# Attention loops written out, and one of two position copies moved from VectorE to ScalarE

**Trace summary.** How to read it: one execution, slowest core, us unless ns; L and a number is a source line. 1 busy time by engine, 2 the same in 40 slices (tenths; PEclk the granted TensorE clock), 3 DMA queues, 4 the chain that set the end, 5 groups by cost and what they waited for, 6 DMA issues and landing times.

```text
span 1541.0 us, 43208 instructions
## 1 busy us (share of the span) xinstructions
PE 1397.5 (91%) x10823; PEld 1148.9 (75%) x10823; DVE 1062.9 (69%) x4483; ACT 908.7 (59%) x2864; POOL 753.2 (49%) x1520
## 2 busy tenths in 40 slices
PE   2564999999999999999999999899999999999997
PEld 1233787878777787778999999677777777777776
DVE  4686887878878787872212211688888888888876
ACT  1131776767667676665445444566666666666664
POOL 0331666667666666660000000466666666666655
PEclk8695999999999999999999999899999999999999
DMA  9775666666666666645666665766666666666652
GB/s 284 275 245 179 193 180 176 178 175 181 178 178 177 174 181 171 181 141 168 206 207 196 206 210 158 201 180 178 176 164 178 164 178 179 172 179 174 178 158 68
DMA packets 441363, 282.15 MB, mean 183 GB/s; under 512 B 18666, under 2 KB 415508, under 8 KB 441236
## 3 DMA queue, kind: packets, MB, share of 16 engines
q1 hardware_dynamic: 433044, 264.12, 59.4%
q0 software_dynamic: 8192, 16.79, 3.9%
HBM read 135.01 MB, written 145.77 MB: 182 GB/s over the span
## 4 chain that ended last, share of the span: by engine, by line
PE 66%; DVE 12%; issue 9%; POOL 6%; SPq 3%; DMA 2%; ACT 1%; DVEq 1%; POOLq 0%; ACTq 0%
PE ps L1428 10%; PE ps L1408 9%; PE ps L1333 9%; PE ps L1297 7%; PE ps L1298 7%; PE ps L1299 7%; PE ps L1397 6%; PE ps L1438 6%; PE ps L1368 3%; POOL yget L663 2%; DVE logit L1109 2%; POOL prob L676 2%; DVE probT L1084 1%; POOL prob L678 1%; DVE acc L1152 1%
## 5 line engine op out<-in xcount | busy, mean ns | idle before, releaser
L802 ACT ACTIVATE prob<-logit,low 128x128 f32<-128x128 f32 x1024 | 403.3, 394 | 305.5 <-DVE low L1109 256.1
L1109 DVE CUSTOM_DVE_ANT_0 logit<-ps,extra 128x128 f32<-128x128 f32 x1024 | 253.8, 285 | 108.4 <-issue 50.4
L676 POOL TENSOR_SCALAR prob<-prob,inv 128x128 f32<-128x128 f32 x512 | 190.0, 371 | 271.1 <-DVE inv L1095 267.4
L1408 PE MATMUL ps<-qk 64*128 64x256 f32 (+1 forms) x2048 | 237.9, 351 | 10.5 <-DVE low L1109 9.9
L1408 PEld LDWEIGHTS ps<-qk 64*128 64x128 f32 x2048 | 178.9, 187 | 87.1 <-ACT qk L786 31.9
L1083 DVE TENSOR_TENSOR probT<-ps,keep 128x256 f32<-128x256 f32 x512 | 213.5, 417 | 38.4 <-PE ps L1397 35.3
L1428 PE MATMUL ps<-probT,val 128*64 128x256 f32 (+1 forms) x2048 | 195.5, 333 | 32.7 <-DVE probT L1084 25.3
L1397 PE MATMUL ps<-ident,prob 128*128 128x128 f32 x1024 | 201.0, 280 | 0.1
L1428 PEld LDWEIGHTS ps<-probT,val 128*64 128x64 f32 x2048 | 129.8, 137 | 86.5 <-DVE probT L1084 28.8
L802 ACT ACTIVATION_READ_ACCUMULATOR prob<-logit,low 128x1 f32 x1024 | 191.1, 187 | 0.0
L678 POOL TENSOR_SCALAR prob<-prob,inv 128x128 f32<-128x128 f32 x512 | 188.0, 367 | 0.0
(11 more groups left out here) (178 smaller groups left out, 2775.3 us busy)
## 6 DMA issues: line engine op xcount, KB each, us to landing
skew<-gst SPq DMA_DIRECT2D x384, 256.0 KB
extra<-skew SPq DMA_DIRECT2D x256, 256.0 KB, 3.3
w1b<-w_d SPq DMA_DIRECT2D x39, 514.0 KB, 3.5
w2b<-w_d SPq DMA_DIRECT2D x39, 320.0 KB, 3.3
x_place<-zero SPq DMA_DIRECT2D x39, 256.0 KB, 2.8
placed<-x_place SPq DMA_DIRECT2D x39, 256.0 KB, 3.7
y_place<-yrow SPq DMA_DIRECT2D x39, 256.0 KB, 2.2
w_d<-w1s SPq DMA_DIRECT2D x1, 4112.0 KB, 11.9
```

Source lines behind the costliest of these rows:

```text
L676: nc.gpsimd.tensor_scalar(prob[:, h, 0:P], prob[:, h, 0:P], inv[:, h, 0:1], 1.0, ALU.mult, ALU.mult).then_inc(norm_made, 1)
L802: ins = nc.scalar.activation(prob[:, h % PB, a:b], logit[:, h % LB, a:b], ACT.Exp, scale=-1.0, bias=low[:, h % LB, t:t + 1], accum_out=tot ...
L1109: ins = nc.vector.tensor_tensor_reduce(out=logit[:, h % LB, a:b], in0=ps[:, S_BANK[n], a:b], in1=extra[:, h, a:b], scale=1.0, scalar=BIG, ...
L1408: mm = nc.tensor.matmul(ps[:, S_BANK[n], cols], qk[rows, pair % 2, 0, q], qk[rows, pair % 2, 1, k], start=True, stop=True)
```

**Starting point.**

| what | before |
|---|---|
| median of 3 runs | 1544.63 us (1541.42 to 1545.48) |
| profiled execution | 1542.83 us, span 1541.0 us |
| TensorE matmul (PE) busy | 1397.5 us (91%) |
| VectorE (DVE) busy | 1062.9 us (69%) |
| ScalarE (ACT) busy | 908.7 us (59%) |
| GpSimd (POOL) busy | 753.2 us (49%) |
| DMA engines' busy share, first half of the attention (200 to 400 us) | 0.63 |
| the same, second half (1100 to 1300 us) | 0.64 |

**Reference program.**

```python
x = L0_attn_X                                  # (32, 256, 128)
xn = _layernorm(x, axis=-1)
x = x + attention(xn, ...) + experts(xn, ...)

# attention: 16 heads of 64, causal, with a bias by distance
R = (X @ Wr + br)                              # 10 weights for each head and query
D_ntT = jnp.where(valid[None, :, :], b_nd[:, jnp.clip(d, 0, maxlen - 1)], 0.0)
extra = jnp.einsum('bhtn,ntp->bhtp', R, D_ntT)
logits = jnp.einsum('bhtd,bhpd->bhtp', Q, K) / math.sqrt(dq) + bias + extra
W = jax.nn.softmax(logits, axis=-1)
A = jnp.einsum('bhtp,bhpd->bhtd', W, V)
return A @ Wproj + bproj

# experts: two of eight by the router, each a gelu layer of 512 and a layer back to 128
```

**Modification.** All attention loops (on SyncE, GpSimd, ScalarE, VectorE and TensorE) become Python loops, so that the program holds every sequence's instructions one after the other, with constants in place of registers. The copy of the position sums of t = 1 from PSUM to `gst` goes from VectorE to ScalarE, where it stands after the slot's exponentials. The semaphore `g_made` becomes one for each t. The loops of the experts and of the preparation stay.

```diff
-        g_made = sem("g_made")
+        g_made = [sem(f"g_made{t}") for t in range(2)]
...
-                wait_apart(sp, g_made, 8 * i + (2 * g + t + 1), filled)
+                wait_apart(sp, g_made[t], 4 * i + (g + 1), filled)
...
-            with sp.Fori(1, HALF - 1) as i:
+            for i in range(1, HALF - 1):
                 spread_body(i)
...
-                with pool.Fori(0, HALF // 2 - 1) as m:
+                for m in range(HALF // 2 - 1):
                     sequence(2 * m + (s0 + 1), 1, way, s0)
                     sequence(2 * m + (s0 + 2), 0, way, s0)
...
+            def positions(count, b, seq, g):
+
+                act.wait_ge(misc_psum, count + 1)
+                wait_from(act, skew_out[1], (seq * GROUPS + g) * 32)
+                nc.scalar.copy(gst[:, 1, :], ps[:, b, :]).then_inc(g_made[1], 1)
+
             def unit(count, b, kind, k, t, seq):
                 if kind == "v":
                     values(count, b, seq, k, t)
                 elif kind == "r":
                     weights(count, b, seq, k)
+                elif t == 1:
+                    positions(count, b, seq, k)
...
                         ins.then_inc(prob_made, 1)
+                    for n, kind, k, t, ahead in units_at(j, 1, more) if heads else []:
+                        unit(len(START) + i * len(UNITS) + n, MISC_BANK[n % 2], kind, k, t, i + ahead)
                     if j % 2 == 0 and here(i, j - 4, heads, start):
...
-                with act.Fori(0, HALF // 2 - 1) as m:
+                for m in range(HALF // 2 - 1):
...
-            def positions(count, b, seq, g, t):
+            def positions(count, b, seq, g):
 
                 dve.wait_ge(misc_psum, count + 1)
 
-                wait_from(dve, skew_out[t], (seq * GROUPS + g) * 16 * (t + 1))
-                nc.vector.tensor_copy(gst[:, t, :], ps[:, b, :]).then_inc(g_made, 1)
+                wait_from(dve, skew_out[0], (seq * GROUPS + g) * 16)
+                nc.vector.tensor_copy(gst[:, 0, :], ps[:, b, :]).then_inc(g_made[0], 1)
...
-                        positions(len(START) + i * len(UNITS) + n, MISC_BANK[n % 2], i + ahead, k, t)
+                        if t == 0:
+                            positions(len(START) + i * len(UNITS) + n, MISC_BANK[n % 2], i + ahead, k)
...
-                with dve.Fori(0, HALF // 2 - 1) as m:
+                for m in range(HALF // 2 - 1):
...
-                with pe.Fori(0, HALF // 2 - 1) as m:
+                for m in range(HALF // 2 - 1):
```

More of the change, by code:

```diff
@@ L380, in unit_taken @@
             else:
-                engine.wait_ge(g_made, 8 * seq + (2 * k + t + 1))
+                engine.wait_ge(g_made[t], 4 * seq + (k + 1))
         BLOCKS_FIRST = 3
@@ L580, in _ @@
             positions(HALF + 1, POSITIONS_AHEAD)
-            with sp.Fori(HALF + 1, B - 1) as i:
+            for i in range(HALF + 1, B - 1):
                 positions(i, POSITIONS_OWN)
@@ L1060, in _ @@
             dve.wait_ge(w_stored, 32)
-            def positions(count, b, seq, g, t):
+            def positions(count, b, seq, g):
                 dve.wait_ge(misc_psum, count + 1)
-                wait_from(dve, skew_out[t], (seq * GROUPS + g) * 16 * (t + 1))
-                nc.vector.tensor_copy(gst[:, t, :], ps[:, b, :]).then_inc(g_made, 1)
+                wait_from(dve, skew_out[0], (seq * GROUPS + g) * 16)
+                nc.vector.tensor_copy(gst[:, 0, :], ps[:, b, :]).then_inc(g_made[0], 1)
             def weights(seq, k):
                 dve.wait_ge(r_high, 2 * seq + (k + 1))
-                wait_from(dve, g_made, 8 * (seq - 1) + (4 * k + 4))
+                for t in range(2):
+                    wait_from(dve, g_made[t], 4 * (seq - 1) + (2 * k + 2))
                 nc.vector.scalar_tensor_tensor(out=rT[:, k, :], in0=r_hi[:, k, :].bitcast(F32), scalar=minus_low[0:RS, :],
@@ L1183, in _ @@
                 for n, (kind, g, t) in enumerate(START):
-                    if kind == "g":
-                        positions(s0 * len(UNITS) + n, MISC_BANK[n % 2], s0, g, t)
+                    if kind == "g" and t == 0:
+                        positions(s0 * len(UNITS) + n, MISC_BANK[n % 2], s0, g)
                 sequence(s0, s0)
-                with dve.Fori(0, HALF // 2 - 1) as m:
+                for m in range(HALF // 2 - 1):
                     sequence(2 * m + (s0 + 1), s0)
```

**Forecast.** TensorE was taken to bound the attention, with some 43 us idle to win. Loops 10 us and copy 13 us make 23 off, less about 2 for ScalarE's delays: 1544.6 - 21 = 1524 us, range 1503 to 1546.

**After the run.** The kernel now needs 2.7% less time.

The changed kernel takes 1502.03 us (median of 4 runs, 1501.79 to 1502.41), the kernel before 1544.76 us in the runs beside it (1541.42 to 1545.48). The ratio is 0.9728, with a 95% interval of 0.9711 to 0.9745: 42.7 us less. The profiled execution's span is 1500.3 us.

The account below looks back on a forecast made before the run.

Parts of the forecast that it names:

- TensorE sets the pace and at most its idle time, some 43 us, can be won: Attention, both halves: TensorE busy 193.40 and 190.59 of 200 us, so only its idle 3.3% and 4.7% can be won.
- The loops bring 10 us: VectorE's issue stall once per two-sequence loop turn, delaying TensorE about 1.2 us in 14 turns; 16 us at most, 10 counted.
- The moved copy brings 13 us in the second half: Second half: TensorE stands still 1.4 us a sequence; the moved copy and fewer register waits return some 0.8 us each, 13 us.
- The mechanism of the copy: VectorE loses four copies of 0.681 us a sequence; ScalarE, which has room, takes them at about 0.582 us, 2.3 in 35.
- About 2 us lost to ScalarE's own delays: On ScalarE, the copies taken over delay a key copy or an exponential, costing about 2 us of the 23 gained.
- The strongest way to the other side: Straight-line instruction fetch over DMA stalls TensorE or VectorE 1.2 us in 28 sequences: 34 us added, 1556 us; slower: chance 0.15.

**Why the prediction was wrong.**

The main cause of the outcome: before, VectorE fell behind in each sequence, and TensorE, which sets the pace, waited for it; in the steady stretches of both halves the change gives back all of that idle time. Between 200 and 560 us TensorE was busy 348.4 us before and 360.0 after, between 990 and 1440 us 429.5 and 450.0. Writing out VectorE's loop alone took the kernel from 1543.8 to 1519.4 us, GpSimd's with it to 1509.9, all five to 1509.1, and the copy moved besides to 1502.0.

- **TensorE sets the pace and at most its idle time, some 43 us, can be won: right, with some luck in the number.** 42.7 us were won, and after the change TensorE is busy 200.00 of 200 us in the windows from which the 43 was worked out. But of the 40.7 us by which the profiled span is shorter only 33.7 are idle time of TensorE, and 7.0 are busy time, which the prediction left as it was.
- **The loops bring 10 us: wrong, and this is the step that failed.** The term was sized by one wait of TensorE, about 1.2 us at the end of a turn, 14 times, and cut to 10. With the loops alone written out the kernel took 1509.1 us, 34.7 less; even with the copy moved first they were still worth 14.8. Three things were left out. First, TensorE pays for what VectorE loses at other places too: with VectorE's loop alone written out, TensorE's waits between 200 and 560 us fell from 11.6 to 1.8 us, and only 5.8 us of them were the wait that was counted. VectorE stalled at each turn end for 1.5 to 1.9 us, and in the first half for 1.1 to 1.5 us once more some 3 us later, 28.0 us in all. Second, a wait against a register's value costs VectorE about 0.11 us more than one against a constant, in every slot. With VectorE's loop as two turns of six sequences in each half, its stalls at turn ends fell from 28.0 to 5.4 us and the registers stayed in 12 of 14 sequences, and only 11.0 of the 24.4 us came that writing out VectorE's loop brings. Third, GpSimd's loop costs 9.5 us in the second half, through a rounding step that VectorE waits for.
- **The moved copy brings 13 us in the second half: right in kind; its size depends on what else changes.** Alone it brings 27.0 us, because it works against the same delays as the loops; on top of the loops it brings 7.1. The prediction added terms that are not additive, and took 0.8 of the 1.4 us that TensorE stood still in a sequence without a reason for the share. It also gave the first half nothing, though TensorE waited 4.0 us between 200 and 560 us for VectorE's masked copies (the copies of the transposed probabilities out of PSUM, through a mask), which the moved copy stood ahead of.
- **The mechanism of the copy was taken as VectorE's load; its place is the larger part.** With the copy left on VectorE but put behind the second pair of masked copies in its slot the kernel took 1528.1 us, 15.8 of the 27.0 us. The other 11 came only with the copy off VectorE.
- **About 2 us lost to ScalarE's own delays: right in kind, at another place.** ScalarE takes the copy in 564 ns and TensorE never waits for it in the steady stretches. At the start of each half it does: 6.4 us in two times for the first keys, where it waited 1.4 before, and 1.9 us in two times for the moved copy itself. What this costs in the end was not measured by itself.
- **The strongest way to the other side, stalls for the instructions of a straight-line program: did not happen.** The two instruction queues moved 2.08 MB in place of 1.23, 0.6% of the DMA engines' time, and in the steady stretches no stall over 0.2 us in issue is left on VectorE. It was at the rolled loop's turn ends that VectorE stalled; that instruction loads were the reason is argued, not shown. The Trainium skill (Runtime: NRT & Kernel Launch, section "Instruction fetch mechanics") states this direction: prefetch hides straight-line code and fails at a taken branch. The traces agree, with 1.5 to 1.9 us at each turn end before and nothing of the kind after.
- The range ended at 1503 us, 1 us above the time: it was centred on half of the idle time coming back, when nearly all of it came.

**What to carry to other kernels.**

When one engine sets the pace and another in-order engine feeds it, sum the idle time of the first and ask whether the change gives the second enough slack to be early in every slot: here all of it came back in the steady stretches, and not a share for each cause. Two changes that both give the second engine slack are not to be added; here each alone brought more than half of the gain (34.7 and 27.0 of 42.7 us). Look at the start of a phase by itself: an engine that has room in the steady part can be late there, as ScalarE was for the first keys. Before moving work to another engine, try it behind the handoff that the pacing engine waits for, as that alone gave 15.8 of 27.0 us here.

**What the runs showed of the hardware that was not expected.**

- A loop's turn end cost VectorE a stall of 1.5 to 1.9 us at the branch, and in the first half a second one of 1.1 to 1.5 us some 3 us later in straight code. The Trainium skill (Advanced Engine Details and Errata, section "Control Flow Timing") has about 108 ns for a compare-and-branch; what the trace shows is over ten times that, so by that figure the branch instruction is a small part of it. Why the second stall is missing in the second half stays open.
- Much of the "issue" ahead of a wait against a register's value seems to be a real wait that the profile doesn't name: between 200 and 560 us VectorE had 26.5 us of issue ahead of the logits before and 3.7 us put down to TensorE; with constants in its stream these were 0.9 and 40.3 us. This is a reading of the two traces and was not tested by itself.
- A loop of one turn may leave no loop and no registers in the program; an experiment that needs them has to keep at least two turns.
- What stays open: how the 13.4 us between two turns and none on VectorE divide. The turn ends left hold 5.4 us of VectorE's idle time, so an estimate from these numbers gives the registers at least 8, if TensorE lost no more than VectorE did there. Open too is which engine's instructions the packets near a turn end were.
